# Where the text is fetched, and how the last chunks of the tied output are finished

### Which function is being tuned?

```python
def reference(x, txt, ...):
    h = _L0_tok_ref(x, ...)                     # local attention: 64 x 256 x 64 tokens
    h = jnp.concatenate([h, txt], axis=1)       # 64 x 384 x 64
    h = h + _L0_attn_ref(_layernorm(h, axis=-1), ...)
    h = h + _L0_ffn_ref(_layernorm(h, axis=-1), ...)
    return h

def _L0_attn_ref(m, gamma, beta, Wq, Wk, Wv, Wg, bg, Wo, bo):
    ...                                         # q, k, v as (128, 192, 8, 32): N, L, H, C
    g = jax.nn.sigmoid(mn @ Wg + bg).reshape(N, L, H, C)
    ...
    o = jnp.einsum('sth,tlhc->slhc', att, v) * g
    return o.reshape(N, L, H * C) @ Wo + bo

def _L0_ffn_ref(x, route_id, ...):
    h = jax.nn.relu(flat @ Wi.T + bi)           # then two layers of shared and routed experts
    ...
```

### What does the change do?

In the first block the fetch of the text moves from ScalarE's queue, behind the first pair's pixels, to SyncE's queue, behind the second pair's pixels and the weights and ahead of the third pair's pixels.

In the tied output the common loop ends with chunk 23's projections, and the rest is written out. The last four chunks (20 to 23) share one Newton root of four times the width and have `normed` and `split` buffers of their own. The last product goes into the bank of the gates, and chunks 19 to 23 are turned into banks that are no longer in use. GpSimd centres chunks 20 to 22, VectorE makes the second float16 part of chunks 21 and 23, and VectorE moves chunk 22 into `zT`. The amount of arithmetic stays the same but for the shared root.

```diff
@@ -398,6 +398,7 @@
...
                 setup.load_split(sp)
                 setup.load_others(sp)
+                sp.dma_start(k.h_tok[:, :, 2, :], w["txt"].rearrange("b t c -> t b c")).then_inc(text_loaded, 16)
                 sp.dma_start(k.gamma_row[:], w["attn_gamma"].partition_broadcast(P)).then_inc(affine_loaded, 16)
                 sp.dma_start(k.beta_row[:], w["attn_beta"].partition_broadcast(P)).then_inc(affine_loaded, 16)
...
@@ -490,7 +491,6 @@
...
                 load_half(act, x, k, 0, 0, 0)
                 load_half(act, x, k, 0, 0, 1)
-                act.dma_start(k.h_tok[:, :, 2, :], w["txt"].rearrange("b t c -> t b c")).then_inc(text_loaded, 16)
                 def reorder(r, slot, half, i):
...
@@ -1340,17 +1340,18 @@
...
-    CH, CHUNKS, LAG = 8, 24, 7
+    CH, CHUNKS = 8, 24
     UNITS = 4
     with ExitStack() as stack:
...
         gate = [t.sb(f"gate{i}", [P, 2, P, CH]) for i in range(2)]
         gatedT = [t.sb(f"gatedT{i}", [P, 2, CH, P]) for i in range(2)]
-        var, root, half_sq = (t.sb(n, [P, 2 * CH]) for n in ("ffn_var", "ffn_root", "ffn_half_sq"))
+        var4, root4, half_sq4, rstd4 = (t.sb(n, [P, 4 * CH]) for n in ("ffn_var", "ffn_root", "ffn_half_sq", "ffn_rstd4"))
+        var, root, half_sq = var4[:, 0:2 * CH], root4[:, 0:2 * CH], half_sq4[:, 0:2 * CH]
         rstd = [t.sb(f"ffn_rstd{i}", [P, 2 * CH]) for i in range(2)]
-        normed = [t.sb(f"ffn_normed{i}", [P, CH, 64]) for i in range(2)]
-        split = [t.sb(f"ffn_split{i}", [P, CH, 2, 64], F16) for i in range(2)]
+        normed = [t.sb(f"ffn_normed{i}", [P, CH, 64]) for i in range(4)]
+        split = [t.sb(f"ffn_split{i}", [P, CH, 2, 64], F16) for i in range(4)]
         v_bank = t.ps("value_bank", [P, 2, 256])
         g_bank = t.ps("gate_bank", [P, 64, CH])
...
@@ -1363,13 +1364,21 @@
...
         hi_ready, split_ready, z_turned, z_moved = t.sem("hi_ready"), t.sem("split_ready"), t.sem("z_turned"), t.sem("z_moved")
         h_stored, joined, bias_joined = t.sem("h_stored"), t.sem("joined"), t.sem("bias_joined")
+        late_centred, late_split, late_moved = t.sem("late_centred"), t.sem("late_split"), t.sem("late_moved")
         expert_turned, expert_moved = t.sem("expert_turned"), t.sem("expert_moved")
+        late_r_bank = g_bank[:].rearrange("p t l -> p (t l)").rearrange("p (l c) -> p l c", c=64)
+        late_z_bank = dict(zip(range(19, CHUNKS), [b[:].rearrange("p a b -> p (a b)").bitcast(F16).rearrange("p (l t) -> p l t", t=P)
+                                                   for b in (o_bank[2], o_bank[3], v_bank, o_bank[0], o_bank[1])]))
         expert_bank = z_bank[:].rearrange("p l t -> p (l t)").bitcast(F32).rearrange("p (e c) -> p e c", e=4)
         def over_chunks(body):
-            for n in range(CHUNKS + LAG):
+            for n in range(CHUNKS):
                 body(n, n % 2)
+        def room(m):
+            return m % 2 if m < CHUNKS - 4 else (m + 2) % 4
         def inside(n):
...
@@ -1403,12 +1412,26 @@
...
                 pool.tensor_copy(k.w_exp[:, :, P:P + 1], k.expert_bias[:].unsqueeze(2)).then_inc(bias_joined, 1)
-                def second_part(m, par):
+                def second_part(m):
                     pool.wait_ge(hi_ready, m + 1)
-                    pool.tensor_tensor(split[par][:, :, 1, :], normed[par][:], split[par][:, :, 0, :], ALU.subtract).then_inc(split_ready, 1)
-                for m in range(CHUNKS):
-                    second_part(m, m % 2)
+                    part = split[room(m)]
+                    pool.tensor_tensor(part[:, :, 1, :], normed[room(m)][:], part[:, :, 0, :], ALU.subtract).then_inc(split_ready, 1)
+                def centre(m):
+                    pool.wait_ge(measured, 4 * m + 4)
+                    mean = k.stats[:, 4 * m:4 * m + 4, :, 1].rearrange("p g m -> p (g m)")
+                    pool.tensor_tensor(normed[room(m)][:], h_half[:, m * CH:m * CH + CH, :], spread(mean, 2, 64),
+                                       ALU.subtract).then_inc(late_centred, 1)
+                for m in range(19):
+                    second_part(m)
+                centre(20)
+                centre(21)
+                second_part(19)
+                pool.wait_ge(split_ready, 19)
+                centre(22)
+                second_part(20)
+                second_part(22)
             @block.tensor
...
@@ -1443,11 +1466,16 @@
...
                     pe.wait_ge(gated_ready, UNITS * n + UNITS)
-                    wait(pe, added, n)
+                    bank = r_bank
+                    if n == CHUNKS - 1:
+                        pe.wait_ge(gate_ready, 4 * CHUNKS)
+                        bank = late_r_bank
+                    else:
+                        wait(pe, added, n)
                     for i in range(CH):
                         for half in range(2):
                             for side in (slice(0, 64), slice(64, 128)):
-                                last = pe.matmul(r_bank[side, i], gatedT[par][:, half, i, side], k.attn_wo[:, half],
+                                last = pe.matmul(bank[side, i], gatedT[par][:, half, i, side], k.attn_wo[:, half],
                                                  start=(half == 0), stop=(half == 1))
                     last.then_inc(out_mm, 1)
...
@@ -1468,11 +1496,16 @@
...
                     last.then_inc(z_turned, 1)
+                def turn_late(m):
+                    for i in range(CH):
+                        last = pe.transpose(late_z_bank[m][:, i, :], split[room(m)][:, i].rearrange("p s c -> p (s c)"), k.ident16[:])
+                    last.then_inc(z_turned, 1)
                 def body(n, par):
                     for a in range(4):
-                        if inside(n):
-                            project_values(n, a)
-                            project_gates(n, a)
+                        project_values(n, a)
+                        project_gates(n, a)
                         if a < 2 and inside(n - 1):
                             mix(n - 1, 1 - par, 2 * a)
...
@@ -1483,6 +1516,21 @@
...
                             turn_experts(3 * (n - 3) + a)
                 over_chunks(body)
+                for unit in range(UNITS):
+                    mix(23, 1, unit)
+                output(22, 0)
+                output(23, 1)
+                turn_normed(18, 0)
+                pe.wait_ge(split_ready, 20)
+                turn_late(19)
+                pe.wait_ge(split_ready, 21)
+                turn_late(20)
+                pe.wait_ge(late_split, 1)
+                turn_late(21)
+                pe.wait_ge(split_ready, 22)
+                turn_late(22)
+                pe.wait_ge(late_split, 2)
+                turn_late(23)
             @block.scalar
...
@@ -1502,27 +1550,40 @@
...
                     act.activation(k.w_exp[:, 4 * a:4 * a + 4, 0:P], expert_bank, ACT.Copy).then_inc(expert_moved, 1)
-                def first_part(m, par):
+                def first_part(m):
                     act.wait_ge(norm_ready, m + 1)
-                    wait(act, z_turned, m - 1)
-                    act.activation(split[par][:, :, 0, :], normed[par][:], ACT.Copy).then_inc(hi_ready, 1)
+                    if m not in (20, 21):
+                        wait(act, z_turned, m - 1 if m < 20 else m - 3)
+                    act.activation(split[room(m)][:, :, 0, :], normed[room(m)][:], ACT.Copy).then_inc(hi_ready, 1)
                 def move_normed(m):
...
                     act.activation(z_rows[:, :, m * CH:m * CH + CH], z_bank[:].rearrange("p l t -> p t l"), ACT.Copy).then_inc(z_moved, 1)
+                def move_late(m):
+                    act.wait_ge(z_turned, m + 1)
+                    act.activation(z_rows[:, :, m * CH:m * CH + CH], late_z_bank[m].rearrange("p l t -> p t l"), ACT.Copy).then_inc(z_moved, 1)
                 def body(n, par):
                     for a in range(4):
-                        if inside(n):
-                            values(n, par, a)
-                            open_gates(n, par, a)
+                        values(n, par, a)
+                        open_gates(n, par, a)
                         if a < 3 and 3 <= n and 3 * (n - 3) + a < 8:
                             move_experts(3 * (n - 3) + a)
...
                             move_normed(n - 7)
                         if a == 3 and inside(n - 5):
-                            first_part(n - 5, 1 - par)
+                            first_part(n - 5)
                 over_chunks(body)
+                move_normed(17)
+                first_part(19)
+                move_normed(18)
+                move_late(19)
+                for m in range(20, CHUNKS):
+                    first_part(m)
+                move_late(20)
+                move_late(21)
+                move_late(23)
             @block.vector
...
@@ -1544,8 +1605,8 @@
...
                     dve.wait_ge(out_mm, n + 1)
                     dve.wait_ge(biased, n // 8 + 1)
```

(52 more changed lines are left out.)

### What did one profiled run look like?

The page is one execution under the profiler, slowest core; times in us unless marked ns, Lnnn a source line. Parts: engine busy times, 40 slices in busy tenths (PEclk is TensorE's granted clock), DMA queues, the critical chain, the costliest instruction groups (busy, mean ns, idle before and its releaser), DMA issues. The chain is left out here.

```text
span 1420.1 us, 58410 instructions
## 1 busy us (share of the span) xinstructions
PE 1315.2 (93%) x22799; PEld 1150.4 (81%) x22799; DVE 1099.1 (77%) x2401; ACT 1028.9 (72%) x5728; POOL 806.0 (57%) x766
## 2 busy tenths in 40 slices
PE   3799999999999999999999888889899999969998
PEld 2699999999999999999999877889577878755565
DVE  2889899989999999989898867745468777764554
ACT  6799999989898989898988345554455555645554
POOL 3488888888888888888887725220820010122221
PEclk9999999999999999999999999999899999989999
DMA  8222222222222222222220050040200000013444
GB/s 262 99 87 92 88 91 91 92 92 91 91 92 91 92 92 91 92 92 92 90 100 3 1 120 3 3 180 4 61 32 4 33 33 33 33 41 72 96 90 89
DMA packets 84116, 107.48 MB, mean 76 GB/s; under 512 B 70738, under 2 KB 73682, under 8 KB 74706
## 3 DMA queue, kind: packets, MB, share of 16 engines
q1 hardware_dynamic: 81506, 99.76, 22.3%
q10 hardware_dynamic: 2352, 4.19, 1.0%
HBM read 87.17 MB, written 18.87 MB: 75 GB/s over the span
## 5 line engine op out<-in xcount | busy, mean ns | idle before, releaser
L515 ACT ACTIVATE x_bank<-x_bank 128x64 f32<-128x64 f32 x2016 | 414.1, 265 | 44.8 <-PE x_bank L649 44.7
L515 ACT ACTIVATION_READ_ACCUMULATOR x_bank<-x_bank 128x1 f32 x2016 | 392.6, 215 | 0.0
L442 POOL TENSOR_TENSOR wv<-wv 128x1024 f32<-128x1024 f32 x189 | 275.5, 1458 | 21.6 <-DVE wv L918 11.7
L699 PE MATMUL v_bank<-w_v,pixel 128*128 128x128 f32 x1496 | 214.8, 287 | 2.9
L686 PE MATMUL k_bank<-w_k,pixel 128*128 128x128 f32 x1536 | 210.3, 285 | 3.5 <-DVE kq L870 3.5
L686 PEld LDWEIGHTS k_bank<-w_k,pixel 128*128 128x128 f32 x1536 | 193.0, 197 | 7.3 <-DVE kq L870 4.1
L699 PEld LDWEIGHTS v_bank<-w_v,pixel 128*128 128x128 f32 x1496 | 191.6, 197 | 9.0 <-DVE wv L918 7.3
L918 DVE TENSOR_TENSOR wv<-v_bank,weight 128x512 f32<-128x512 f32 x251 | 170.0, 677 | 32.5 <-PE v_bank L699 26.8
L870 DVE TENSOR_TENSOR kq<-k_bank,q 128x512 f32<-128x512 f32 x256 | 174.4, 681 | 2.0 <-PE k_bank L686 1.8
L428 POOL TENSOR_TENSOR f<-pixel 128x1024 f32<-128x1024 f32 x48 | 113.5, 2364 | 80.4 <-ACT pixel L504 80.4
L878 DVE TENSOR_REDUCE l_bank<-kq 128x128 f32<-128x1024 f32 x128 | 155.9, 1218 | 0.0
(11 more groups left out here) (228 smaller groups left out, 2724.9 us busy)
## 6 DMA issues: line engine op xcount, KB each, us to landing
zT<-in_x SPq DMA_DIRECT2D x62, 1024.0 KB, 5.1
tokens_buffer<-h_scratch SPq DMA_DIRECT2D x1, 6144.0 KB, 18.4
h_scratch<-tokens_buffer SPq DMA_DIRECT2D x6, 1024.0 KB, 4.2
res<-h_scratch SPq DMA_DIRECT2D x32, 192.0 KB, 2.6
out<-final SPq DMA_DIRECT2D x32, 192.0 KB, 2.4
h_scratch<-tokens_buffer SPq DMA_DIRECT2D x2, 2048.0 KB, 15.9
zT<-in_x ACTq DMA_DIRECT2D x2, 1024.0 KB, 6.4
h_scratch<-in_txt SPq DMA_DIRECT2D x1, 2048.0 KB, 10.6
```

The source lines that it names most:

```text
L442: pool.tensor_tensor(s[:, 0:m], s[:, 0:m], s[:, m:2 * m], ALU.add).then_inc(agg_part, 1)
L515: last = act.activation(bank[:, n], bank[:, n], ACT.Square, accum_out=squares[slot % 2][:, group, img:img + 1])
L699: last = pe.matmul(bank[:, j, :], patches(slot, half, i, j), k.w_v[:], start=True, stop=True)
```

### What were the times without the change?

| quantity | before |
|---|---|
| time, median of 3 runs | 1422.02 us (1420.6 to 1422.8) |
| the profiled execution's own time | 1421.81 us |
| its span in the trace | 1420.1 us |
| mean granted TensorE clock | 0.986 |
| TensorE matmul busy | 1315.2 us (93%) |
| weight loads busy | 1150.4 us (81%) |
| VectorE busy | 1099.1 us (77%) |
| ScalarE busy | 1028.9 us (72%) |
| GpSimd busy | 806.0 us (57%) |

### Did it help?

The kernel now needs 1.2% less time.

The changed kernel takes 1405.36 us, the median of 4 runs (1403.56 to 1406.13), beside 1422.41 us for the kernel before: a ratio of 0.9878 with a 95% interval of 0.9861 to 0.9895, so 17 us less.

What follows compares the result with a forecast made beforehand. The prediction took engine waits at the start and at the end of the tied output as the bound, with TensorE nearly always busy between. 1422.0 - 6.5 - 6.0 = 1409.5 us, between 1405 and 1415 us in 8 cases of 10.

Steps and rivals of the forecast that it cites:

- both places: Start and end of the tied output: engines wait there, so time taken out moves everything behind; the shifts should be kept.
- The start: First block: with the text behind the weights, first weights land near 12 us instead of 20.18 us; worth 6.5 us.
- ScalarE's wait of 6.94 us: Start: ScalarE's own work then sets the pace, so its wait counts almost whole, 6.5 us.
- The end: End of the tied output: earlier last product and root, plus a shorter way behind the root, together 6 us.
- The last product: End of the tied output: with its own bank and uninterleaved multiplications it starts near 1255.8 us instead of 1259.00 us.
- the joint root: End of the tied output: one root directly behind the last product is there near 1262.3 us, 4 us earlier.
- four buffers, own banks and two engines: End of the tied output, behind the root: they make the 9 us through one bank 7 us.
- The risk that was named: Start: text holds back third pair's pixels, ScalarE starves, VectorE blocks; about 9 us lost, near 1425 us; slower 0.03.

### Why was the prediction right?

The time was forecast at 1409.5 us, a gain of 12.5 us: 6.5 us at the start, 6 us at the end of the tied output. It was 1405.36 us, 17 us less than before, and so only 0.4 us inside the lower end of the forecast range (1405 to 1415 us). The direction was right, and so was the view that both places are waited for and that what they win is kept. The sizes were off in opposite ways, and 3.7 us between the two traces belong to neither place. That the time lies inside the range is in part luck: the start won 4.3 us more than forecast, the end 2 us less.

**The main cause.** Two thirds of the gain are the text's place. In the kernel before, 2 MB of text in 256-byte pieces were asked for at 1.93 us and moved together with the weights that all engines wait for. With nothing but this fetch moved behind the weights the kernel took 1410.12 us instead of 1421.94 us, 11.8 us less; the first weights landed at 13.8 instead of 20.2 us, and the tied output began 11.3 us earlier. With the text kept in ScalarE's queue but asked for at 22.67 us, the first weights came at 13.6 us, within 0.6 us of the changed kernel: it is the time of moving that counts, not the queue. The Trainium skill, "DMA: Bandwidth & Descriptors", section "Issuing engines are not separate DMA queues", says that transfers run on the same 16 DMA engines and interleave, whichever engine started them. The runs agree as far as they go: once the text was asked for behind the weights, these came equally early with it in either queue.

**The start was put too low (6.5 us forecast, 10.8 us measured).** The step that failed was that ScalarE's wait of 6.94 us sets what can be won. That wait shrank by only 4.8 us (6.94 to 2.13 us). The chain that ended last before was VectorE's: ScalarE's last square was done at 33.0 us, and VectorE came to use it only at 39.86 us. VectorE had to work through the attention's weights first. They land at 31.79 us before and at 23.97 us after, 7.8 us earlier. Behind them a float16 copy and a subtraction took 2.26 and 1.37 us before and 0.23 and 0.29 us after, 3.1 us more. Together that is the 10.9 us by which the first turn of the normalised means moved (43.26 to 32.33 us). The two operations were long because GpSimd was summing pixels at that moment: with GpSimd made to wait in the kernel before, they took 0.23 and 0.29 us, and the kernel 1417.73 us instead of 1421.94 us.

The Trainium skill, "SBUF — State Buffer", section "SBUF: two separate sides", says that GpSimd shares a pair of ports with those VectorE operations that run in a two-port mode or read two inputs from SBUF; the one that comes first holds the pair for its whole instruction, and the other is fully blocked. These rows agree: a copy of 0.23 us lasted 2.26 us beside a GpSimd addition of 2.37 us and ended with it. The earlier weights moved this copy out of GpSimd's way, and they moved another operation into it, on 64 x 128 elements at 15.09 us, which took 2.31 us after and 0.28 us before.

**The end was put too high (6 us forecast, 4 us measured).** Its first half was right: the last product was forecast 3.2 us earlier and the joint root 4 us earlier, and counted from the last chunk's first mixing product they came 3.54 us and 4.1 us earlier. With the joint root alone undone, the stretch from this mixing product to the first product of the feed-forward took 25.76 us instead of 21.81 us, as long as before the change: without it, the new banks, buffers and shared work won nothing. Of this difference 1.6 us came from one product that then ran at about half clock (granted clock 0.53).

The step that failed was that four buffers, own banks and two engines would shorten the way from the root to the last move from 9 to 7 us; it took 8.98 us. The runs show VectorE slowed beside GpSimd once more: beside GpSimd's subtractions two of VectorE's six operations took 1.64 us each instead of 0.68 us. With all second float16 parts made on VectorE, none on GpSimd, and the operations put in chunk order, the way took 7.5 us (1250.33 to 1257.86 us) and the stretch 20.36 us. That run changed the order together with the engine, so the 1.45 us it won are not shown to be the engines' conflict alone.

**What is in neither place.** 1.3 us before the last chunk's first mixing product and 2.4 us of the feed-forward also separate the two profiled executions. The first of these stretches (from the first product of the tied output) took between 248.51 and 249.93 us in the eight traces, and 248.55 us in one whose code is that of before except for GpSimd's wait at the start: its 1.3 us are the spread between executions. The feed-forward, whose code never changes, took 143.6 to 144.4 us in the three traces with the old end and 142.0 to 143.6 us in the five with the new one, some 1 us less on average. The granted clock over its first 7 us was 0.56 to 0.67 with the old end and 0.72 to 1.00 with the new one. So about 1 us of the feed-forward's 2.4 us goes with the new end, through TensorE's clock; three and five single executions suggest this and don't prove it. The rest is the profiled execution after, which had the full clock at once and is the fastest of its four (1403.56 us; the others 1405.2 to 1406.1 us).

**The risk that was named**, that the text ahead of the third pair's pixels starves ScalarE and holds up VectorE, did not come true, but narrowly. These pixels were asked for at 31.44 us instead of 23.79 us, yet ScalarE never waited for them, and VectorE waited 0.38 us for the text. With the text asked for 5 us later, at 22.67 us, VectorE waited 9.16 us for it, and the whole kernel took 1412.29 us.

### What carries over to other kernels?

At the start of a kernel, order the transfers by when their data is first used. Give a bulk transfer in small pieces a place behind the small loads that everything waits for but ahead of what comes later; ScalarE's or SyncE's queue made no difference to the weights here, except that a busy engine asks late. When a load comes earlier, follow the chain of every engine behind it, not only the longest wait of one. And before work is shared between VectorE and GpSimd, look at what VectorE does at the same moment: here the stretch was 1.45 us shorter when VectorE took back GpSimd's two subtractions, in another order. One joint chain of small steps for four chunks in place of two chains won 4 us, of which 1.6 us came through TensorE's clock.

### What was not expected of the hardware?

- Some small operations of VectorE took about as long as the GpSimd operation they met: 0.23 us became 2.26 us, a step of 0.17 us on 128 x 16 elements became 1.05 us, and 0.28 us became 2.31 us. Not all do: in the trace after, VectorE's last root steps and the normalising of the means (31.05 to 32.27 us), which have one of their two inputs in PSUM, kept their 0.23 and 0.42 us while GpSimd added pixels (30.88 to 33.24 us).
- TensorE's clock was low behind one short pause and not behind another: behind 3.21 us of idle time the last product of the tied output ran at a granted clock of 0.53 and took 3.63 us; in the kernel before, behind 2.82 us, it ran at 1.00 and took 2.08 us.
- SyncE's own issue of the transfers slowed beside the text: the last two small loads ahead of the second pair's pixels took 3.03 and 1.72 us to issue before and 0.60 and 0.64 us after, so that these pixels were asked for at 11.32 us before and at 7.81 us after. In the changed kernel it is the small load behind the text that took 12.26 us to issue.
- The kernel before took 1415.76 us on one chip and 1421.94 us on another, on the same code. On the faster one the first weights of the kernels with the moved text landed at 11.0 to 11.5 us instead of 13.0 to 13.8 us. There the kernel with the moved text whose end was as long as before took 8.0 us less than the kernel before, so the text's place may be worth less there than the 11.8 us measured on the other chip (an estimate, as the text alone was not run there).
